# Order of 39 expert slots over three weight lanes: the two-lane slots moved from the end to the start

### What does this kernel compute?

```python
logits = x2 @ router_w
top_p, top_e = jax.lax.top_k(softmax(logits), 2)
# tokens sorted by expert; for each expert e:
h = gelu(xd @ w_in[e] + b_in[e])        # 1024 -> 1024
y = (h @ w_out[e] + b_out[e]) * sp      # 1024 -> 1024
out = zeros.at[st].add(y)
x = layernorm(x + out)
```

### Which lines change?

The order of lanes is `0 1 0 1 0 1 0 1 0`, then ten rounds of `1 2 0`, in place of ten rounds of `0 1 2` and then `0 1 0 1 0 1 0 1 0`. The blocks of each lane and their order in the lane are the same. The first loads of each lane name its first slot, which is 10 for lane 2.

```diff
-ORDER = [0, 1, 2] * 10 + [0, 1] * 4 + [0]
+ORDER = [0, 1] * 4 + [0] + [1, 2, 0] * 10
 STEP = [ORDER[:j].count(ORDER[j]) for j in range(NS)]
 CHUNK = [LANE_FIRST[ORDER[j]] + STEP[j] for j in range(NS)]
@@
             for lane in range(3):
                 e.wait_ge(s[f"c_pre{lane}"], 32)
-                load_win(lane)
-                load_wout(lane)
+                load_win(ORDER.index(lane))
+                load_wout(ORDER.index(lane))
```

### What does the profiler show before the change?

How to read it: one execution, slowest core, us unless ns; L and a number is a source line. 1 busy time by engine, 2 the same in 40 slices (tenths; PEclk the granted TensorE clock), 3 DMA queues, 4 the chain that set the end, 5 groups by cost and what they waited for, 6 DMA issues and landing times.

```text
span 1169.6 us, 18945 instructions; the slowest of 8 cores (1146.3 to 1169.6 us)
## 1 busy us (share of the span) xinstructions
PE 942.3 (81%) x5698; PEld 482.6 (41%) x5698; DVE 568.7 (49%) x1402; ACT 436.3 (37%) x865; POOL 257.0 (22%) x293
## 2 busy tenths in 40 slices
PE   2338999999999999999999974699969997996300
PEld 1113454455455545554555431355535553552100
DVE  2103656655665566556655654243423432342386
ACT  1103454545454545454545450122212221221276
POOL 9000001110111011101110112453333332221383
PEclk9768999999999999999999996699989998998755
DMA  9999999999999999971011195232592238108486
GB/s 149 168 165 166 150 123 101 122 129 117 111 121 121 127 105 128 121 104 29 1 28 29 54 321 167 62 96 77 166 405 87 67 111 327 55 28 300 132 276 235
DMA packets 48913, 157.31 MB, mean 134 GB/s; under 512 B 13936, under 2 KB 14192, under 8 KB 46256
## 3 DMA queue, kind: packets, MB, share of 16 engines
q0 software_dynamic: 34272, 110.43, 55.0%
q1 hardware_dynamic: 14544, 45.67, 11.9%
HBM read 342.98 MB, written 60.56 MB: 345 GB/s over the span
## 4 chain that ended last, share of the span: by engine, by line
PE 68%; DMA 9%; DVE 5%; ACT 5%; issue 5%; another core or an unknown queue 3%; DVEq 2%; ACTq 2%; POOL 1%; POOLq 0%; SPq 0%
PE PA L411 26%; PE PA L518 8%; DMA BIG<-wit,WORK 5%; PE PC L711 5%; PE PD L712 5%; PE T L372 4%; PE PA L687 3%; PE PA L689 3%; DMA BIG<-wk 3%; PE PB L687 3%; PE PB L689 3%; DVEq L930 1%; ACT BIG L889 1%; PE T L405 1%
## 5 line engine op out<-in xcount | busy, mean ns | idle before, releaser
L411 PE MATMUL PA<-BIG,WORK 128*128 128x512 bf16 x1536 | 364.0, 387 | 40.3 <-DMA BIG<-wv 17.3
L411 PEld LDWEIGHTS PA<-BIG,WORK 128*128 128x128 bf16 x1536 | 148.8, 100 | 205.1 <-issue 55.1
L306 POOL TENSOR_SCALAR WORK<-iota_s,pk 128x128 bf16<-128x128 bf16 x32 | 19.3, 604 | 627.7 <-DVE pk L1084 626.8
L518 PE MATMUL PA<-BIG,WORK 128*128 128x512 bf16 x512 | 123.5, 386 | 1.1 <-DVE BIG L1235 1.0
L711 PE MATMUL PC<-BIG,WORK 128*128 128x512 bf16 x312 | 118.2, 379 | 1.4 <-ACT WORK L884 1.4
L712 PE MATMUL PD<-BIG,WORK 128*128 128x512 bf16 x312 | 118.2, 379 | 0.0
L880 ACT ACTIVATE WORK<-WORK 128x1024 bf16<-128x1024 f32 x39 | 41.3, 1059 | 187.5 <-DVE WORK L1269 187.5
L323 POOL DMA_INDIRECT BIG<-wot,WORK x39 | 38.6, 990 | 200.2 <-DVE WORK L1284 199.4
L687 PE MATMUL PA<-BIG,WORK 128*128 128x512 bf16 x160 | 65.6, 410 | 21.0 <-DMA BIG<-wit,WORK 21.0
L687 PE MATMUL PB<-BIG,WORK 128*128 128x512 bf16 x152 | 61.3, 403 | 10.2 <-DMA BIG<-wit,WORK 10.1
L518 PEld LDWEIGHTS PA<-BIG,WORK 128*128 128x128 bf16 x512 | 47.1, 99 | 50.1 <-issue 5.1
(11 more groups left out here) (220 smaller groups left out, 1554.5 us busy)
## 6 DMA issues: line engine op xcount, KB each, us to landing
wit<-win POOLq DMA_DIRECT2D x8, 2048.0 KB, 309.5
wot<-wout POOLq DMA_DIRECT2D x8, 2048.0 KB, 325.9
yrow<-WORK SPq DMA_DIRECT2D x39, 256.0 KB, 2.0
out<-BIG SPq DMA_DIRECT2D x16, 512.0 KB, 5.3
WORK<-x SPq DMA_DIRECT2D x15, 512.0 KB, 13.8
BIG<-wit SPq DMA_DIRECT2D x3, 2304.0 KB, 9.6
BIG<-wot SPq DMA_DIRECT2D x3, 2304.0 KB, 17.0
BIG<-wv POOLq DMA_DIRECT2D x1, 4096.0 KB, 55.8
```

The lines of the kernel that those rows point to most:

```text
L411: i = e.matmul(dst, xfm[:, cs(c)], W[:, base + c * stride:base + c * stride + 512], start=(c == 0), stop=(c == 7))
L518: i = e.matmul(PAH[half], ogT[:, cs(cc)], W3[:, cc * 1024 + half * 512:cc * 1024 + half * 512 + 512], start=(cc == 0), stop=(cc == 15))
```

### What were the times without the change?

| | us |
|---|---|
| median of 3 runs | 1168.22 (1165.7 to 1174.4) |
| profiled execution | 1171.19 |
| its span, slowest core (core 1) | 1169.6 |
| spans of the cores | 1159.3, 1169.6, 1146.3, 1148.5, 1150.3, 1150.0, 1154.5, 1154.9 |
| TensorE busy in the span | 942.3 |
| first product, first start | 739.1 |
| wait of TensorE on first-matrix loads | 31.1 in 7 waits, longest 7.8 |

### What was predicted before the run?

TensorE was taken to bound the expert stage at 7.8 us a slot, broken only by changes of expert. The two pairs' 23 us were to become 8 to 15, saving 8 to 15 us: 1155 us predicted, range 1144 to 1167.

### Faster or slower?

Faster: a run takes 0.52% less time than it did.

The kernel after takes 1162.89 us against 1169.37 us (medians of 30 runs each), a ratio of 0.9948 with a 95% interval of 0.9934 to 0.9962: half a per cent faster, 6.5 us. The forecast was 1155, 13 us less than the 1168.22 then known.

A forecast was written before the change was run, and what follows sets the result against it.

The forecast's parts named there:

- the old pair on two lanes: Core 1's changes of expert at slots 37 and 38 in the old order, claimed to cost 14.6 us.
- the same two changes on three lanes with a slot between them: Core 1's changes at slots 36 and 38 in the new order, claimed to cost 0 to 3 us.
- A load on two lanes at slot 9: New order's start: nearly alone, the load was to cost 6 us, with the slow clock 8.
- slot 11: Second change of expert in the new order's start, claimed to add up to 4 us.
- the triple keeps its cost: Three successive changes, slots 13 to 15 before, 22 to 24 after, claimed to keep three lanes and the same cost.
- a triple 5 us dearer: Part of the strongest slow way, with an adjacent pair at the start running into first gathers on every core; about 1180 us.
- a core with changes in adjacent slots of the new start: Where slots 7 and 8 both change on two lanes, up to 14.6 us is given back; that core may set the end.
- the old pair on three lanes: Core 1's changes at slots 27 and 28 in the old order, claimed to cost about 8.6 us and some more.

### Why was the prediction wrong?

**What caused the measured gain.** A change of expert costs TensorE the time until the first matrix lands, less the slack, which is the time from the load's issue to TensorE's need of it. With three lanes the slack was about 11.3 us, with two 3.5. A pause is what a slot takes above 7.8 us. Core 1 changed expert in two successive slots of the old two-lane end, which cost 14.6 us; in the new order these loads fall on three lanes with a slot between them and cost nothing: TensorE was busy 21.68 of 33 us there before, and 33.00 of 33 after. With core 1's changes given to all cores, the old order's last pair cost 11.1 to 18.1 us on each and the new order's at most 1.1, and the time differed by 11 to 17 us. Without any weight moves core 1 ended at 1128.4 us, no later than any other core. Not all of the 14.6 us was kept: its five other changes of expert cost 24.5 us before and 27.3 after, and the two-lane start 2.8 us more. Its pauses fell from 39.9 to 30.2 us in the traces, its usual span from 1167.3 to 1160.0, and the kernel's time from 1169.37 to 1162.89.

**Right: the price of the old end and the free new end.** The forecast gave 14.6 us for the old pair on two lanes and 0 to 3 for the same two changes on three lanes with a slot between them; the latter cost 0. A load on two lanes at slot 9 was to cost 8 us with its slow matmuls, and slot 11 up to 4: 9.9 and 0 were measured. The wait itself was 7.2 us, and 2.7 us went to matmuls behind it. Of these slow matmuls, the chain on core 1 after the wait shows:

```profile
825.11 0.59 PE PB L687
825.70 0.43 PE PB L689
826.12 0.43 PE PB L687
...
829.97 0.36 PE PB L689
830.32 0.22 PE PB L687
```

A matmul advances the chain by 0.43 us, then by 0.22. The granted clock, third number from the end, is 0.50 and then 1.00 there, the lower and the upper of TensorE's two levels, 1.2 and 2.4 GHz:

```profile
825.00:829.50 4.50, 4.39 (x11) 1.66 (x12) 0.00 (x0) 0.00 (x0) 0.00 (x0) 0.50 1.00 307
830.50:835.00 4.50, 4.50 (x30) 2.29 (x28) 1.82 (x2) 1.06 (x1) 0.00 (x0) 1.00 0.96 344
```

By the Trainium skill's "TensorE: Matmul & The Clock Gate", Part 1, an idle array falls back to 1.2 GHz and sustained work releases it. The trace agrees: TensorE had waited for 7.2 us before the slow matmuls.

**Wrong: "the triple keeps its cost".** This is the main step that failed on core 1. Three changes of expert in successive slots on three lanes cost 13.1 us before and 17.4 after, though the slack is the same and the sum had nothing for a difference. The forecast named a triple 5 us dearer, but only as part of a way to a slower kernel. The DMA engines were full in both (share 1.00 and 0.99), but moved 385 and then 344 GB/s. The neighbour core explains the rate as far as two traces can, if the cores' spans started at nearly the same time, which no trace shows. In the old order core 1 loaded beside core 0 at first and without it at the end. Kernel before, core 0 and then core 1, over the same stretches of each span:

```profile
837.00:854.00 17.00, 13.52 (x71) 6.32 (x70) 4.33 (x6) 2.08 (x2) 2.94 (x3) 0.87 0.99 347
862.00:870.00 8.00, 8.00 (x51) 4.11 (x50) 3.31 (x5) 2.28 (x3) 3.14 (x4) 1.00 0.25 71
```

```profile
837.00:854.00 17.00, 16.83 (x103) 8.54 (x101) 6.22 (x8) 4.17 (x5) 5.88 (x6) 1.00 1.01 338
862.00:870.00 8.00, 8.00 (x38) 3.58 (x37) 1.82 (x2) 1.06 (x1) 0.00 (x0) 0.84 1.02 432
```

Core 1 got 338 GB/s while core 0 moved 347, and 432 while core 0 moved 71. In the new order core 0 kept loading. Kernel after, core 0 and then core 1:

```profile
919.00:945.00 26.00, 23.82 (x133) 11.60 (x132) 8.29 (x12) 6.24 (x6) 7.52 (x8) 0.93 0.96 306
945.00:966.00 21.00, 19.94 (x126) 10.28 (x125) 8.04 (x10) 5.22 (x5) 7.84 (x8) 1.00 0.67 219
```

```profile
919.00:945.00 26.00, 17.93 (x113) 9.25 (x111) 7.51 (x10) 5.78 (x6) 8.82 (x9) 0.89 0.99 325
945.00:966.00 21.00, 15.06 (x74) 6.92 (x75) 3.44 (x5) 2.08 (x2) 2.93 (x3) 0.81 0.99 366
```

Core 1 got 325 GB/s while core 0 moved 306, and 366 while core 0 moved 219. With core 1's changes on all eight cores the triple cost about 20 us in either order, at 330 and 325 GB/s. So, as far as these runs show, what a triple costs hangs on who else loads then, and an order moves that too. The Trainium skill's "HBM Reference", Specifications, says that two cores share one memory domain's bandwidth, about 425 GB/s for a core alone and 358 with both. The numbers above agree roughly: 432 GB/s beside a nearly idle neighbour, and 338 beside 347. That it is the pair and not all eight cores fits the kernel before, where cores 3, 4 and 6 loaded too while core 1 got its 432 GB/s:

```profile
862.00:870.00 8.00, 8.00 (x51) 4.04 (x49) 3.31 (x5) 2.28 (x3) 2.94 (x3) 1.00 0.96 353
862.00:870.00 8.00, 7.95 (x52) 4.11 (x50) 3.31 (x5) 2.08 (x2) 2.31 (x3) 1.00 0.95 373
862.00:870.00 8.00, 8.00 (x50) 4.04 (x48) 3.11 (x4) 2.08 (x2) 2.95 (x3) 1.00 0.95 346
```

No run changed the neighbour's loads alone.

**Missed: the price of a two-lane start without any change.** Three slots at the start paused 2.8 us in all on core 1. With all weight moves taken out, slots 3 and 5 show the same pauses (1.3 and 0.8 us), so no weight transfer causes them: an empty load needs about 3 us to report (3.05 and 2.57 where it was waited for), and the second gather of rows that GpSimd issues in these slots cuts the slack of 3.5 us by 1.3. The third pause, 0.8 us at slot 7, is not of this kind: GpSimd issues one gather there, and the load reported after 3.88 us. Without weight moves it was gone, and its cause stays open.

**Named but not priced in: the other cores.** The forecast said that a core with changes in adjacent slots of the new start may set the end, and then took core 1's saving for the kernel's. Core 0 changes expert at slots 7 and 8 and paused 21.8 us at slots 7 to 9 after. Part of it was not foreseen at all: slot 9 has no change of expert there, yet it waits longest. GpSimd's issues on core 0, kernel after (start, us, line, tiles, idle before and releaser), and TensorE's matmul of slot 9:

```profile
817.92 0.99 POOL L323 DMA_INDIRECT BIG<-wot,WORK  x1 [13.60 <-DVE WORK L1284]
819.21 0.97 POOL L329 DMA_INDIRECT BIG<-xrow,WORK  x1 [0.30 <-issue]
820.48 0.99 POOL L316 DMA_INDIRECT BIG<-wit,WORK  x1 [0.30 <-issue]
```

```profile
834.76 0.58 PE L687 MATMUL PB<-BIG,WORK 128*128 128x512 bf16 x1 [8.60 <-DMA BIG<-wit,WORK]
```

The load of 820.48 moves nothing, but it stands behind the second matrix of slot 8, issued at 817.92, and reports at 834.41, 13.93 us after its issue. From 818.0 to 834.4 us the core's DMA engines moved 3.4 MB, enough for one matrix of 2304 KB beside the gathered rows and too little for two. With the first-matrix load issued ahead of that second matrix, the pause at slot 9 fell from 10.2 to 0.8 us. Over all eight cores the two traces show pauses of 204 us before and 209 after: the change moves pauses between cores, and the metric gains because the cores that were last lose theirs. Usual spans of cores 3 and 5 rose by 6.2 and 2.1 us. The last core of a run after is 1161.2 us in the median, 1.2 above core 1's own; before it was 1167.7, 0.4 above, with cores 0 and 1 together 11 us above the next. So the other cores took 0.8 us of core 1's saving.

**The sum, and some luck in it.** For core 1 the forecast was 8 to 15 us less, and the forecast time took 13. In the two traces it was 9.7, inside that range, but two errors of 2.8 us cancel in it: the old pair on three lanes was priced at 8.6 us and some more and cost 11.4, and the pauses of the new start had no price. The triple's 4.3 us is the largest term missed.

**The base.** The profiled core 1 before, 1169.6, was 2.3 us above its usual span, which is why 9.7 us in the traces are 7.3 in its usual span and, with the other cores' 0.8, 6.5 in the kernel's time. Core 0, usually at 1167.2, showed 1159.3, so core 1 looked like a lone straggler. Why core 0 usually ends 12 us earlier after the change, where its traces differ by 3, stays open.

### What carries over to other kernels?

Price a prefetch by its slack, from issue to need, and count where in the schedule slack is short; moving the short-slack stretch pays only if fewer loads fall in it. Where work depends on each core's data, do the sum for every core and take the largest, and take several runs' spans, not one profile, for the cores that are near the top. Before reordering slots, look at what a load is queued behind: issuing the first matrix ahead of the preceding slot's second one gave 15 us more where the order gave 6.5.

### What did the runs show of the hardware?

An indirect load whose indices all lie out of bounds is not free: with no weights moving it reports after 2.1 to 4.3 us (median 2.4), and one issued 2.56 us behind a 2304 KB load on the same queue only after 13.93 us. Core 1's loads with its DMA engines full ran at 432 GB/s while its neighbour moved 71, though three other cores moved 346 to 373, and at 325 to 338 while the neighbour moved 306 to 347. The last load of a triple took 22.60 us where the neighbour had stopped loading and 26.46 where it had not.
